# Leaving out twelve dummy matmuls a sequence in a fused two-layer transformer kernel

### Which function is being tuned?

```python
xn = layernorm(x)
a = xn + global_latent_attn(rmsnorm(xn, norm1_w), ...)   # 16 heads of 8, causal
a = a + local_gqa_attn(rmsnorm(a, norm2_w), ...)         # 16 heads of 8, causal, window of 32
f = sum_e combine[:, e] * (gelu(xn @ w1[e] + b1[e]) @ w2[e] + b2[e]) + shared(xn)   # 8 experts, 2 chosen
x = x + a + f
xn = layernorm(x)
x = x + causal_attn(xn) + experts(xn)                    # 1 head of 128; 8 experts, 2 chosen, fixed capacity
```

### Which lines change?

The three calls `keep_warm(4)` outside of the local loop are left out. The eight matmuls within that loop stay.

```diff
                     for _ in range(EARLY):
                         second(early=True)
                     turn_heads(0, 12)
-                    keep_warm(4)
                     pe.wait_ge(values.sem, values.at(s, 1))
                     U = GLOBAL_UNITS
...
                     attn.inc(project_out(T - 1, wo_g, T))
                     hidden(HC)
-                    keep_warm(4)
                     turn(1, y2, normed2)
...
                     for _ in range(EARLY):
                         second(early=True)
                     turn_heads(1, 12 + len(U) + 12)
-                    keep_warm(4)
                     pe.wait_ge(values.sem, values.at(s, 2))
                     U = LOCAL_UNITS
```

### What did one profiled run look like?

The page is one execution under the profiler, slowest core; times in us unless marked ns, Lnnn a source line. Parts: engine busy times, 40 slices in busy tenths (PEclk is TensorE's granted clock), DMA queues, the critical chain, the costliest instruction groups (busy, mean ns, idle before and its releaser), DMA issues.

```text
span 2504.6 us, 38149 instructions
## 1 busy us (share of the span) xinstructions
PE 2153.8 (86%) x14182; PEld 1313.0 (52%) x14182; DVE 1181.5 (47%) x4584; ACT 1316.9 (53%) x2297; POOL 255.4 (10%) x262
## 2 busy tenths in 40 slices
PE   2889989889899988989898898988888998988954
PEld 1454555546455554645555464555645455564533
DVE  3334554635455463544536454553645446363532
ACT  2646555564655556465554646555464655546500
POOL 0000010101001010100101010010101001010035
PEclk9999999999999999999999999999999999999967
DMA  6000000000000000000000000000000000000002
GB/s 176 1 5 5 1 14 1 9 5 10 5 1 14 1 9 5 9 5 1 14 1 10 5 6 8 1 14 1 9 5 1 14 1 10 5 10 5 1 19 29
DMA packets 52635, 27.99 MB, mean 11 GB/s; under 512 B 16729, under 2 KB 49378, under 8 KB 52450
## 3 DMA queue, kind: packets, MB, share of 16 engines
q1 hardware_dynamic: 45538, 23.37, 3.6%
q0 software_dynamic: 6912, 2.18, 0.7%
HBM read 16.02 MB, written 10.63 MB: 11 GB/s over the span
## 4 chain that ended last, share of the span: by engine, by line
PE 61%; issue 11%; DVE 11%; ACT 7%; POOL 6%; DMA 3%; SPq 1%; POOLq 0%; DVEq 0%; ACTq 0%
PE bank L1169 15%; PE bank L1146 9%; PE bank L1204 9%; PE bank L1197 5%; PE bank L1193 4%; PE bank L1213 3%; POOL slot_d L494 3%; PE bank L1183 3%; ACT QKT L553 3%; PE bank L1252 2%; PE bank L1227 2%; DMA slot_d<-entry,slot 1%; ACT hidT L543 1%; PE bank L1220 1%; POOL small L472 1%
## 5 line engine op out<-in xcount | busy, mean ns | idle before, releaser
L1169 PE MATMUL bank<-w,hidT 128*128 128x128 f32 x4608 | 652.2, 283 | 37.2 <-DVE acc L852 33.7
L1169 PEld LDWEIGHTS bank<-w,hidT 128*128 128x128 f32 x4608 | 572.3, 192 | 179.2 <-issue 122.8
L561 ACT ACTIVATE probs<-bank,lift 128x512 f32<-128x512 f32 (+2 forms) x1024 | 575.6, 639 | 116.3 <-PE bank L1197 110.1
L543 ACT ACTIVATE hidT<-bank,b 128x512 f32<-128x512 f32 x576 | 362.5, 706 | 155.3 <-PE bank L1146 154.7
L852 DVE SCALAR_TENSOR_TENSOR acc<-bank,cw,acc 128x128 f32<-128x128 f32 x512 | 172.4, 347 | 491.6 <-PE bank L1169 316.3
L472 POOL TENSOR_TENSOR small<-small,consts 128x4 f32<-128x4 f32 x66 | 67.1, 1016 | 1998.3 <-DVE small L721 946.5
L1204 PE MATMUL bank<-probs,V 128*32 128x512 f32 (+2 forms) x2048 | 245.5, 551 | 0.0
L1146 PE MATMUL bank<-xnT_hi,w_hi 128*128 128x512 f16 x576 | 229.8, 399 | 15.7 <-POOL xnT_lo L481 10.9
L567 ACT ACTIVATE oparts<-bank 128x384 f32<-128x384 f32 (+2 forms) x160 | 81.9, 512 | 280.2 <-PE bank L1204 280.2
L1146 PE MATMUL bank<-xnT_hi,w_lo 128*128 128x512 f16 x576 | 229.1, 398 | 0.0
L1146 PE MATMUL bank<-xnT_lo,w_hi 128*128 128x512 f16 x576 | 228.2, 396 | 0.0
(11 more groups left out here) (198 smaller groups left out, 2555.8 us busy)
## 6 DMA issues: line engine op xcount, KB each, us to landing
x<-x_dram SPq DMA_DIRECT2D x17, 256.0 KB
xn_d<-xn SPq DMA_DIRECT2D x16, 256.0 KB, 2.3
out_dram<-out_sb SPq DMA_DIRECT2D x16, 256.0 KB, 2.4
hidT<-in_L_ffn_w_dram SPq DMA_DIRECT2D x1, 2048.0 KB
slot_d<-entry,slot POOLq DMA_INDIRECT x128
w_a<-in_L_ffn_W_dram SPq DMA_DIRECT2D x1, 1024.0 KB, 10.4
w_b<-in_L_ffn_V_dram SPq DMA_DIRECT2D x1, 1024.0 KB, 9.8
out_dram<-zero_rows_dram SPq DMA_DIRECT2D x1, 1024.0 KB, 12.0
```

The source lines that it names most:

```text
L543: evac.inc(nc.scalar.activation(hidT[:, k % 3, c, :], ring_at(evac.n)[:, :], ACT.Gelu, bias=b1[:, e, c:c + 1], scale=1.0 / W1_SCALE))
L561: evac.inc(nc.scalar.activation(probs[:, i % (3 * KVH), 0:n], b[:, 0:n], ACT.Exp, bias=lift[:, 0:1], scale=ATT_SCALE))
L1169: ins = nc.tensor.matmul(y, hidT[:, n % 3, c, t * P:(t + 1) * P], w2[:, e, c, :], start=(c == 0), stop=(c == HC - 1 and e != E))
```

### How long did it take before?

| What | Value |
|---|---|
| profiled execution | 2506.45 us |
| its span | 2504.6 us |
| TensorE busy | 2153.8 us (86% of the span) |
| ScalarE busy | 1316.9 us (53%) |
| VectorE busy | 1181.5 us (47%) |
| TensorE in the chain that ended last | 61% |
| granted TensorE clock, mean of the span | 0.97 |
| matmuls of `keep_warm` (L1183) | 320, each 378 to 391 ns by the record |

### What was expected?

TensorE, busy for 86% of the span, was taken to bound the kernel. From 2518.8 us, 18 saved, 21 for falls behind the second normalisation and 4 for falls at loop entries gave about 2526 us, range 2492 to 2562.

### Faster or slower?

New time over old: 1.0136, so slower.

The kernel became slower: 2552.11 us (median of four runs, 2545.82 to 2555.63) against 2517.97 us for the kernel before in the same runs, a ratio of 1.0136 with a 95% interval of 1.0113 to 1.0158, or some 34 us. Its mean granted clock (0.970) is that of slower executions of the same kernel too, so the clock does not tell where those 11.5 us lie, and this stays open.

What follows compares the result with a forecast made beforehand.

Steps and rivals of the forecast that it cites:

- the saving at 18 us: Ahead of the two score loops: leaving out the dummies gives back 18 us over 16 sequences, between 13 and 28 us.
- The step behind the 13 us: At the loop entries: ScalarE's first exponential had idled only 0.42 us, so the loop may take up no more, 13 us.
- Nothing is saved in the middle: Ahead of the second normalisation's wait for VectorE: leaving the group out gives nothing; the gap grows by about 0.9 us.
- Falls behind the second normalisation: Behind the wider gap there: seven more sequences pay about 3 us each for a clock fall, 21 us together.
- Falls at the two loop entries: At both loop entries, where ScalarE holds TensorE back: there may be some clock falls, counted as 4 us.
- The way to the other side: Whole kernel: clock keeps falling early and harmlessly, only saved issue time shows, about 2501 us; faster by over 0.2%: chance 0.36.

### Why was the prediction right in direction and had one term too small?

**The main cause.** The kernel became 34 us slower (ratio 1.0136) because TensorE ran at its 1.2 GHz level for longer: in the profiled executions the mean granted clock went from 0.970 to 0.939 (0.936 to 0.941 in all four timed runs), and TensorE's busy time rose by 23.6 us with 192 matmuls fewer. Of the sixteen sequences, 15 fell to half clock at the global loop's entry, 11 behind the second normalisation and 7 at the local loop's entry, where the profiled execution before had 0, 4 and 0. That the fall itself costs the time was shown within one execution: with the global group alone left out, the global stretch took 50.14 us in a sequence at half clock and 47.60 us in the next one at full clock, with the same instructions and the same waits ahead of them. By groups, leaving out the global four alone cost 0.49%, the middle four alone 0.73%, and the local four alone nothing measurable (0.9991, 0.9980 to 1.0002).

**The levels.** The granted clock read 1.00 or 0.50, with values between only where a stretch held a change of level. The Trainium skill, page "TensorE: Matmul & The Clock Gate", section "What's actually happening", names the same two levels, 2.4 and 1.2 GHz; the trace agrees. The section "A second HAM failure mode: psum-queue depth-cycling" of that page says, of a kernel that cycles through PSUM banks, that short idle times between groups of matmuls were frequent enough to make the clock swing; the trace agrees that short gaps are enough, since behind the turning of the heads no gap of TensorE ahead of a fall at the global entry was longer than 1.34 us.

**What the dummies themselves cost.** The prediction put the saving at 18 us, between 13 and 28 us. Right in size: undisturbed sequences without the dummies ran 0.56 us faster behind the global entry (47.60 for 48.16 us) and 0.74 us behind the local one (82.05 for 82.79 us), which makes 21 us over 16 sequences. The step behind the 13 us, that a loop can take up no more than the 0.42 us for which ScalarE's first exponential had waited, did not hold at the local entry: there the first exponential came 0.41 us earlier without the group, but the fifth 0.75 us earlier (6.30 for 7.05 us behind the first copy of the heads). With the two entry groups moved ahead of the wait and all twelve dummies still there, an undisturbed sequence took 144.88 us for 146.17 us, which is again 21 us over 16 sequences. That kernel took 2495.47 us, 20 us less than the 2515.28 us of the kernel before, although six falls at the global entry took back part of it in the profiled execution.

**Nothing is saved in the middle.** Right: TensorE waits for VectorE there, and its gap grew from 1.53 to 2.40 us.

**Falls behind the second normalisation.** The prediction expected seven more sequences to pay about 3 us each, 21 us. The mechanism was right. That there were exactly seven more (11 for 4) is partly luck, for the count does not follow from this gap alone: with only the middle group left out the gap was the same 2.40 us, and there were five more. The stretch from the second normalisation's power (GpSimd) to the local copies of the heads lost 28.7 us, as most falls were now long ones: about 19 us, where 15.23 us is undisturbed, so some 4 us for 3. Part of it came back behind: up to the next global copies it took mostly 81.45 us after a long fall, and 82.04 us in the one sequence without a fall in either stretch.

**Falls at the two loop entries.** This is the term that was mis-sized. The prediction noted that ScalarE holds TensorE back there and counted 4 us for both. The trace after shows 22 falls. The global stretches lost 17.5 us although 0.56 us a sequence were saved, so the falls alone cost about 17.5 + 9 = 26 us; the local ones gained only 2.0 us where 15 x 0.74 = 11 us were to be saved, so about 9 us net were paid. Together that is some 35 us where 4 us had been counted. So the 46.7 us between the two traces divide, but for rounding, into -20 saved, +29 in the middle, +35 at the entries and +2.3 at start and tail; the 35 us are what is left when the saving is taken out, and no run measured them by themselves. The timed medians show 34 us and not 46.7, since the profiled execution of the kernel before was a fast one; which term is smaller in the others is not shown. The forecast of 2526 us was 26 us too low, though inside its range.

**The way to the other side**, a clock that keeps its pattern so that only the saved issue time shows (2501 us), did not come about by leaving dummies out. Moving them into the wait gave nearly this time (2495.47 us), though not with an unchanged clock: six global entries fell, where none had.

### What carries over to other kernels?

Dummy matmuls that seem to cost time on TensorE's path should be priced against the granted clock of the stretch behind them, not by their own duration: here 21 us of issue time kept away more than twice as much in falls. Before leaving them out, look whether an idle gap of the engine lies just ahead: put there, the same dummies cost no time in an undisturbed sequence here, and the saving remained with 11 falls at the three places for 33. Where a clock falls in some sequences of an execution and not in others, compare those sequences with each other; this prices the fall without a further kernel.

### What did the hardware show that had not been expected?

The three groups seem not to be independent of each other, as far as one profiled execution of each kernel shows. With the global group alone left out, the falls behind the second normalisation disappeared (from four to none, 12.3 us gained), and seven appeared at the local entry (12.2 us lost), though the dummies of both places were still there. With the local group alone left out, three of the four falls in the middle were gone as well. The separate losses (0.49%, 0.73% and -0.09%) add up to 1.13% for 1.36% of the whole, whose interval begins at 1.13%; so the times alone do not show a dependence.

In every kernel here a place fell in some sequences and not in others; where two such sequences were compared, the instructions and the waits ahead were the same. What decides between them was not tried.
